# Loading the second group's weights and masks in the quantised layer's stage, and moving gamma's matmul to another bank

**Profiler page.** One profiled execution on the slowest core, in us unless ns is written; L12 is line 12 of the kernel. 1 busy time (PEld: TensorE's weight loads), 2 busy tenths in 40 slices (PEclk: granted clock), 3 DMA queues, 4 the chain that ended last, 5 costly groups with the idle time before them and its releaser, 6 DMA issues. The chain is left out here.

```text
span 2427.9 us, 34921 instructions
## 1 busy us (share of the span) xinstructions
PE 1907.2 (79%) x13155; PEld 1390.7 (57%) x13155; DVE 1343.5 (55%) x2867; ACT 940.4 (39%) x2583; POOL 407.5 (17%) x390
## 2 busy tenths in 40 slices
PE   7788787878887585045999899999998788886891
PEld 3555576767666332034567786568775666665560
DVE  6788744444354534873474542664626479457445
ACT  2122242423342124600372831564624852862232
POOL 0344410000000000413352000340001002003005
PEclk9999989998999687567999999899999899899895
DMA  5000055050500100003000000000002201001334
GB/s 177 1 0 1 1 205 206 1 206 1 206 1 1 39 0 0 0 1 115 1 2 10 9 1 1 1 1 1 1 2 60 71 17 36 1 1 35 121 107 117
DMA packets 66714, 106.73 MB, mean 44 GB/s; under 512 B 13792, under 2 KB 48823, under 8 KB 66551
## 3 DMA queue, kind: packets, MB, share of 16 engines
q1 hardware_dynamic: 63194, 96.04, 11.8%
q0 software_dynamic: 3072, 8.39, 1.1%
q10 hardware_dynamic: 288, 0.13, 0.0%
HBM read 52.20 MB, written 52.35 MB: 43 GB/s over the span
## 5 line engine op out<-in xcount | busy, mean ns | idle before, releaser
L587 ACT ACTIVATE second_P<-banks,second_most 128x120 f32<-128x120 f32 (+2 forms) x512 | 193.3, 418 | 34.7 <-DVE second_most L625 29.8
L609 POOL TENSOR_TENSOR second_P<-second_P,second_ri 128x256 f32<-128x256 f32 (+1 forms) x128 | 102.7, 828 | 184.9 <-DVE second_ri L630 184.7
L625 DVE TENSOR_REDUCE second_most<-banks 128x2 f32<-128x256 f32 (+1 forms) x192 | 104.1, 584 | 52.6 <-PE banks L513 52.5
L625 DVE TENSOR_REDUCE third_most<-banks 128x2 f32<-128x512 f32 x128 | 81.1, 684 | 90.6 <-PE banks L501 90.4
L587 ACT ACTIVATE third_P<-banks,third_most 128x256 f32<-128x256 f32 x256 | 118.4, 492 | 15.3 <-DVE third_most L625 15.3
L1774 POOL TENSOR_TENSOR sq_out<-S,q 128x512 f32<-128x512 f32 x64 | 90.5, 1421 | 182.3 <-ACT S L1756 182.3
L587 ACT ACTIVATION_READ_ACCUMULATOR second_P<-banks,second_most 128x1 f32 x512 | 118.4, 233 | 0.0
L501 PE MATMUL banks<-second_kT,second_qT 16*128 16x120 f32 (+2 forms) x1024 | 99.6, 323 | 1.3 <-issue 1.1
L208 ACT ACTIVATE second_P<-banks 128x512 f32<-128x512 f32 x24 | 14.5, 603 | 220.8 <-PE banks L199 154.5
L249 POOL TENSOR_TENSOR first_rstd<-first_mv,minus_half 128x2 f32<-128x2 f32 x32 | 22.5, 702 | 460.5 <-DVE first_mv L237 460.5
L527 PE MATMUL banks<-ident,second_P 128*128 128x128 f32 (+1 forms) x640 | 97.2, 298 | 0.0
(11 more groups left out here) (464 smaller groups left out, 4787.0 us busy)
## 6 DMA issues: line engine op xcount, KB each, us to landing
rows<-zero_rows SPq DMA_DIRECT2D x4, 9728.0 KB, 30.6
xr<-rows SPq DMA_DIRECT2D x47, 128.0 KB, 2.0
rows<-yr SPq DMA_DIRECT2D x47, 128.0 KB, 1.7
first_mask_u<-in_mask SPq DMA_DIRECT2D x16, 240.0 KB, 2.9
first_maskT_u<-in_maskT SPq DMA_DIRECT2D x8, 480.0 KB, 6.1
xT_all<-in_xT SPq DMA_DIRECT2D x4, 512.0 KB, 6.3
x_all<-in_x SPq DMA_DIRECT2D x1, 2048.0 KB, 14.1
f<-in_w2f SPq DMA_DIRECT2D x2, 1024.0 KB, 9.3
```

The costliest lines, as they stand in the source:

```text
L587: act.activation(b.P[s][:, at_j, cols], ps[:, at_j, cols], ACT.Exp, bias=b.most[s][:, at_j, n * TILES + t:n * TILES + t + 1], accum_out=b. ...
L609: pool.tensor_tensor(exps, exps, b.ri[s][:, t, head:head + 2].unsqueeze(2) .to_broadcast([P, 2, cols.stop - cols.start]), ALU.mult).then_i ...
L625: dve.tensor_reduce(dst, src, X, ALU.max, negate=True).then_inc(g(L + "_mx", s), 1)
```

**Timings so far.**

| | before |
|---|---|
| median of 3 runs | 2431.7 us (2427.06 to 2431.85) |
| time of the profiled execution | 2429.67 us |
| its span | 2427.9 us |
| PE busy | 1907.2 us, 79% of the span |
| DVE busy | 1343.5 us, 55% |
| ACT busy | 940.4 us, 39% |
| POOL busy | 407.5 us, 17% |
| mean granted TensorE clock | 0.894 of full speed |

**Task.**

```python
# quantised layer: weights in blocks of 32, activations by their largest value
x = act_qdq(x)
up = act_qdq(x @ lpbq_dequant(w_up).T)
gate = act_qdq(x @ lpbq_dequant(w_gate).T)
sig = fixed_qdq_u16(jax.nn.sigmoid(gate))
gate = act_qdq(gate * sig)
o = act_qdq(gate * up)
return o @ lpbq_dequant(w_down).T

# second group, causal attention
q = (x @ Wq), k = (x @ Wk), v = (x @ Wv)      # 16 heads, d_k 16, d_v 64
scores = where(causal, -inf, q k^T / 4);  ctx = softmax(scores) v;  return ctx @ Wo

# second group, ternary layer
def _quantize(W):
    gamma = jnp.mean(jnp.abs(W))
    return jnp.clip(jnp.round(W / (gamma + EPS)), -1.0, 1.0)
h = jax.nn.relu(jnp.einsum('bsd,fd->bsf', x, _quantize(W1)) + b1)
out = jnp.einsum('bsf,df->bsd', h, _quantize(W2)) + b2
```

**Patch.** Six loads of the second group (aqk, av, f1, f2, the causal mask and smask) have buffers of their own, allocated around both stages, and are issued in the quantised layer's first region, behind that layer's three weights. They share one semaphore, second_in, that the second group waits for. The causal mask no longer lands in a part of a stream's buffer. In the second group the context loads come first, then the remaining seven loads. Gamma's matmul moves from the head of TensorE's program to place 5, into the second bank of the last stream; the wait for gamma moves from the first sample to the fourth, and VectorE's 1/gamma from place 1 to place 5.2. At the end of the third group's streams four DMA resets, one for each semaphore, replace one over their range.

```diff
--- before.py
+++ after.py
@@ -1998,6 +1998,8 @@
     def _(sp):
         for n, name in enumerate(("w_up", "w_gate", "w_down")):
             sp.dma_start(b.wnat[n], chunked(b.dram[name])).then_inc(g("loaded", n), 16)
+        for dst, source in b.before_second:
+            sp.dma_start(dst, source).then_inc(b.second_in, 16)
         for n in range(3):
             sp.wait_ge(g("loaded", n), 16)
 
@@ -2464,6 +2466,18 @@
 LAG = 3
 
 
+def second_weights(nc, b, ctx):
+
+    sb = lambda n, shape, dt=F32: ctx.enter_context(nc.sbuf_tensor(n, shape, dt))
+    d = b.dram
+    aqk, av, f1, f2 = sb("aqk", [P, DC, 2 * D]), sb("av", [P, DC, NH * DV2]), sb("f1", [P, DC, FF2]), sb("f2", [P, FF2 // P, D])
+    sm8, causal32 = sb("sm8", [P, TILES, SK], U8), sb("causal2", [P, P])
+    b.second_weights = (aqk, av, f1, f2, sm8, causal32[:, :])
+    b.before_second = [(aqk[:, :, :], chunked(d["w2aqk"])), (av[:, :, :], chunked(d["w2av"])),
+                       (f1[:, :, :], chunked(d["w2f1"])), (f2[:, :, :], chunked(d["w2f2"])),
+                       (causal32[:, :], d["causal"]), (sm8[:, :, :], d["smask"].rearrange("(t p) k -> p t k", p=P))]
+
+
 def phase_second(nc, b):
 
     b.phase = "second"
@@ -2485,12 +2499,11 @@
         b.oT = {"L2a": b.hT, "L2x": b.xT}
         b.vw = pair("vw", [P, TILES, NH * DV2])
         b.vn = [a[:, 0:1, 0:NH * SLOT] for a in b.vw]
-        aqk, av, ao = sb("aqk", [P, DC, 2 * D]), sb("av", [P, DC, NH * DV2]), sb("ao", [P, NH * DV2 // P, D])
+        aqk, av, f1, f2, sm8, causal32 = b.second_weights
+        ao = sb("ao", [P, NH * DV2 // P, D])
         xq, xk, xv, xo = (sb(n, [P, DC, D]) for n in ("w2xq", "w2xk", "w2xv", "w2xo"))
-        f1, f2 = sb("f1", [P, DC, FF2]), sb("f2", [P, FF2 // P, D])
         b.b1, row_b2 = sb("b1", [P, FF2 // P]), sb("row_b2", [P, D])
-        causal32, b.causal = b.r[3][:, 0, 0:P], sb("causalb", [P, P], BF16)
-        sm8 = sb("sm8", [P, TILES, SK], U8)
+        b.causal = sb("causalb", [P, P], BF16)
         b.smask = sb("smask", [P, TILES, SK], BF16)
         valid, gam = sb("valid", [P, TILES]), sb("gam", [P, 2])
 
@@ -2500,11 +2513,7 @@
         h2x = Units("L2x", [(0, SK)], (1.4, 1.5, 2.8, 0, 1.1, 1, 0.6, 0.6), 1, "shared")
         b.heads = {"L2a": h2a, "L2x": h2x}
 
-        loads = [("qk", aqk[:, :, :], chunked(d["w2aqk"])), ("v", av[:, :, :], chunked(d["w2av"])),
-                 ("masks", causal32, d["causal"]),
-                 ("masks", sm8[:, :, :], d["smask"].rearrange("(t p) k -> p t k", p=P)),
-                 ("ternary", f1[:, :, :], chunked(d["w2f1"])), ("ternary", f2[:, :, :], chunked(d["w2f2"])),
-                 ("two", ao[:, :, :], chunked(d["w2ao"])), ("two", xq[:, :, :], chunked(d["w2xq"])),
+        loads = [("two", ao[:, :, :], chunked(d["w2ao"])), ("two", xq[:, :, :], chunked(d["w2xq"])),
                  ("two", xk[:, :, :], chunked(d["w2xk"])), ("two", xv[:, :, :], chunked(d["w2xv"])),
                  ("two", xo[:, :, :], chunked(d["w2xo"])), ("two", b.b1[:, :], d["b2f1"]),
                  ("two", row_b2[:, :], d["row_b2"].partition_broadcast(P))]
@@ -2526,7 +2535,7 @@
             @block.sync
             def _(sp):
                 for k, (name, dst, src) in enumerate(loads):
-                    if name == "two" and loads[k - 1][0] != "two":
+                    if k == 0:
                         for n in range(STREAMS):
                             load_context(sp, g, b, n, n)
                     sp.dma_start(dst, src).then_inc(g("in_" + name), 16)
@@ -2559,20 +2568,21 @@
                 in_order([pool_first(pool)] + [pool_program(pool, n) for n in range(NB)])
 
 
-            spot = b.ps[0][:, 1, 0:2]
+            spot = b.ps[STREAMS - 1][:, 1, 0:2]
+
+            def pe_first(pe):
+                yield 5
+                pe.wait_ge(g("sums"), 2)
+                pe.matmul(spot, lhsT=b.ones[:, :], rhs=gam[:, :], start=True, stop=True).then_inc(g("gamma"), 1)
 
             def pe_program(pe, n):
                 s, gn, at = n % STREAMS, Sample(g, n, n // STREAMS, SECOND), place(n)
-                if n == 0:
+                if n == STREAMS - 1:
                     yield at
-                    pe.wait_ge(g("sums"), 2)
-                    pe.matmul(spot, lhsT=b.ones[:, :], rhs=gam[:, :], start=True, stop=True).then_inc(g("gamma"), 1)
+                    pe.wait_ge(g("gammas"), 1)
                 yield from enter_pe(pe, gn, b, s, 0, at, "L2f_x")
-                if n == 0:
-                    pe.wait_ge(g("gammas"), 1)
                 if n < STREAMS:
-                    pe.wait_ge(g("in_qk"), landed["qk"])
-                    pe.wait_ge(g("in_v"), landed["v"])
+                    pe.wait_ge(b.second_in, 16 * len(b.before_second))
                     pe.wait_ge(g("masks"), 2)
 
                 for part in causal_pe(pe, gn, b, s, "in", at + causal):
@@ -2590,7 +2600,7 @@
 
             @block.tensor
             def _(pe):
-                in_order([pe_program(pe, n) for n in range(NB)])
+                in_order([pe_first(pe)] + [pe_program(pe, n) for n in range(NB)])
 
             def act_program(act, n):
                 s, gn, at = n % STREAMS, Sample(g, n, n // STREAMS, SECOND), place(n)
@@ -2613,14 +2623,13 @@
 
             def dve_first(dve, link):
                 yield -10
-                dve.wait_ge(g("in_masks"), landed["masks"])
+                dve.wait_ge(b.second_in, 16 * len(b.before_second))
                 dve.tensor_copy(b.causal[:, :], causal32).then_inc(g("masks"), 1)
                 dve.tensor_scalar(b.smask[:, :, :], sm8[:, :, :], -NEG, NEG, ALU.mult, ALU.add)
                 dve.tensor_reduce(valid[:, :], sm8[:, :, :], X, ALU.max).then_inc(g("masks"), 1)
-                dve.wait_ge(g("in_ternary"), landed["ternary"])
                 for n, w in enumerate((f1[:, :, :], f2[:, :, :])):
                     dve.tensor_reduce(gam[:, n:n + 1], w, XY, ALU.add, apply_absolute_value=True).then_inc(g("sums"), 1)
-                yield 1
+                yield 5.2
                 dve.wait_ge(g("gamma"), 1)
                 link(dve.tensor_scalar(gam[:, :], spot, 1.0 / (FF2 * D), EPS, ALU.mult, ALU.add))
                 dve.reciprocal(gam[:, :], gam[:, :]).then_inc(g("gammas"), 1)
@@ -2763,7 +2772,8 @@
                 in_order([pool_first(pool)] + [pool_program(pool, n) for n in range(NB)])
                 for s in range(STREAMS):
                     pool.wait_ge(scattered[s], 16 * TILES * TOP * NB // STREAMS)
-                pool.dma_reset(range_of(scattered))
+                for sem in scattered:
+                    pool.dma_reset(range_of([sem]))
 
             def pe_program(pe, n):
                 s, gn, at = n % STREAMS, Sample(g, n, n // STREAMS, THIRD), place(n)
@@ -2858,15 +2868,19 @@
         b.ps = [b.pst[:, 4 * s:4 * s + 4, :] for s in range(SB)]
         b.first_in = ctx.enter_context(nc.semaphore("first_in"))
         b.zeroed = ctx.enter_context(nc.semaphore("zeroed"))
+        b.second_in = ctx.enter_context(nc.semaphore("second_in"))
         with ExitStack() as first:
             first_weights(nc, b, first)
             phase_state(nc, b)
             if phases > 1:
                 phase_first(nc, b)
-        if phases > 2:
-            phase_quantised(nc, b)
+        with ExitStack() as second:
+            if phases > 2:
+                second_weights(nc, b, second)
+                phase_quantised(nc, b)
+            if phases > 3:
+                phase_second(nc, b)
         if phases > 3:
-            phase_second(nc, b)
             phase_third(nc, b, out)
         else:
             def show(g, block):
```

**Outcome.** New time over old: 0.9931, so faster.

| | before | after |
|---|---|---|
| median | 2430.65 us, 9 runs (2425.32 to 2441.51) | 2414.7 us, 9 runs (2408.56 to 2420.49) |
| ratio, 95% interval | | 0.9931 [0.9913, 0.995] |
| span of the profiled execution | 2427.9 us | 2413.7 us |
| mean granted TensorE clock | 0.894 | 0.896 |

The changed kernel is faster by 0.7%, some 17 us by the ratio, with an interval from 12 to 21 us. The ratio is not exactly the quotient of the two medians, which is 0.9934. The medians lie 16 us apart and the two profiled executions 14.2 us. The forecast was 2415.7 us.

A forecast was written before the change was run, and what follows sets the result against it. The prediction took TensorE, busy 452 of 480 us in the second group's long stretch, to bound that stage. From 2431.7 us it took 18 gained at the entry and added 2 of costs: 2415.7 us, between 2410 and 2424.

The forecast's parts named there:

- The gain at the entry: Second group's entry: with weights already there, transposes start at about 1120.4, first projection at about 1122.3; 18 us gained.
- the masks at 0.9 us: Second group's entry: the masks take 0.9 us and fall inside the 1.87 us from transposes to first projection.
- Gamma off the path: Second group: gamma's matmul, behind two streams' projections, waits for nothing; result some 6 us earlier, GpSimd has 12 us spare.
- Carried to the end: Second group's long stretch: TensorE, busy 452 of 480 us, bounds the stage, so an earlier start moves everything behind it.
- the way to a slower kernel: Second group's long stretch: granted clock 0.97 becomes 0.93, costing 19 us; with w_up 5 us late, about 2438 us; slower 0.03.
- The 2 us taken off the gain: Whole kernel: about 1 us for w_up and about 1 us for added semaphore clears and four resets.
- a later w_up: Quantised layer: w_up, taken up by VectorE at 802.96, has 3.6 MB behind its load; about 1 us lost.
- semaphore clears and four resets instead of one: Added semaphore clears and four resets in place of one: about 1 us lost, not readable from a row.

**Why the prediction was right.**

- **The main cause.** The kernel is faster because TensorE starts the second group's first projection 2.42 us after the stage's entry instead of 20.13 us: 17.71 us are gone from the entry. Two waits made up those 20 us, and each was tested alone. With only gamma's matmul (it adds up the mean by which the ternary weights are scaled) moved out of the head of TensorE's program, the projection came 7.86 us after the entry, then held by the masks' transfer, and the kernel ran at 0.9957 [0.9936, 0.9977] of the time before. With only the loads moved ahead, it came 9.08 us after the entry, then held by VectorE's sums for gamma, and the kernel ran at 0.9955 [0.9938, 0.9972]. With both it ran at 0.9931 [0.9913, 0.995]. The intervals overlap; it is the three distances at the entry that tell the parts apart.
- **The gain at the entry.** I forecast 18 us, by keeping the old 1.87 us between the transposes and the first projection behind a start at once. It was 17.71 us. The distance was 2.24 us, since the projection waited 1.12 us for VectorE's masks. I had put the masks at 0.9 us from the old rows and inside the rest; beside GpSimd's memset the conversions took 1.81 and 1.79 us. That step missed, by 0.36 us: with the memsets held back until the masks were done, the distance was 1.88 us.
- **Gamma off the path.** I forecast that gamma's matmul would wait for nothing behind two streams' projections, and that GpSimd's quantising would end 12 us before GpSimd's next work. The matmul's row has no wait, and the spare time is 12.46 us. TensorE's first use of the quantised weights comes some 237 us after they are done.
- **Carried to the end.** TensorE is busy over 452 of 480 us of the second group's long middle stretch, and I took it that an earlier start would move everything behind it. From the first projection to the third group's entry it was 678.98 us before and 679.56 us after, and from there to the end 605.96 and 606.10 us. I had named as the way to a slower kernel that a shorter rest of TensorE could lower the granted clock in that stretch. It did not: 0.97 both times.
- **The 2 us taken off the gain did not exist.** I took off 1 us for a later w_up, the first of the quantised layer's weights. VectorE began on it 0.19 us after it had begun the step ahead (0.16 us long), against 0.20 us before; no wait for a transfer stood there. With the six loads behind, w_up, w_gate and w_down landed in 5.3, 7.2 and 8.5 us, against 5.3, 7.1 and 8.4 us. I took off another 1 us for semaphore clears and four resets instead of one. From the quantised layer's last copy to the entry it is 1.05 us both times, and from the third group's last normalisation to the first matmul of the experts' stage 43.62 us before and 43.67 us after. Without this term the sum would have been 2414.0 us by the measured 17.71 us, against a measured 2414.7 us: a difference far inside what single medians scatter, so the time alone could not have told the term from nothing. That the forecast, 2415.7 us, came within 1 us of the measured median is in part luck: it started from 2431.7 us, the median of three runs, where nine runs gave 2430.65, and 2430.65 - 17.71 = 2412.9 us lies 1.8 us on the other side.
- **What the profiled pair adds.** The profiled executions of the two kernels differ by 14.2 us, not 17.7. Of the rest, 0.73 us came before any changed instruction, 0.7 us behind the first projection, and 2.0 us lie in the quantised layer, where the new loads run. No run shows these 2.0 us to be the loads' cost: the stretch up to the last up and gate matmul took 153.15 us in a kernel without loads there and 150.36 us in one with all of them. The same first 24 matmuls took 11.96 to 13.56 us in six executions; the granted clock rose from 0.50 to full 2.9 us into them where they took 11.99 us and 6.1 us into them where they took 13.56 us.
- **Traffic beside compute.** The six loads move 3.8 MB by the profile's sizes (I had said 3.6). They arrive while VectorE quantises the layer's weights, and VectorE's steps took what they did before. The Trainium skill, "SBUF — State Buffer", section "Who interferes with whom", says that transfers never contend with a compute engine. The trace agrees, with the step that takes the largest value of each block at 1.75 us both times.

**What to carry to other kernels.**

When an engine waits at a stage's entry, write down every chain that ends there and when each would release it alone. Here one was worth 12.3 us alone, the other 11.0 us, and both 17.7 us: the gain of both together is neither the larger of the two nor their sum. A one-off computation such as a scale for weights that are used much later belongs behind the first work of the streams, not at the head of an engine's program. And where one profiled execution seems to show a cost of 2 us in another stage, compare that stage over several kernels, with and without the suspect: here it moved by 2.8 us by itself.

**What the runs showed of the hardware.**

VectorE's two small conversions into bfloat16 took 0.23 and 0.28 us by themselves and 1.81 and 1.79 us when they came just behind the start of a GpSimd memset of about 1.8 us. In the changed kernel they ended at 1124.88 and 1125.01, and the memset, 1.80 us long from 1123.00, at 1124.80. The next memset, from 1124.75, took 2.01 us where the others took 1.80. Reductions did not suffer: the two sums took 4.46 us beside the memsets and 4.48 us with none. The Trainium skill, "SBUF — State Buffer", section "Who interferes with whom", states that casts, copies and tensor_scalar can, when their operands meet its conditions, enter a mode that needs the port pair shared with GpSimd, that whichever is issued first holds it for its whole instruction, and that reductions never contend on this chip. The three pairs of durations agree. With the conversions first, nothing was lost on either engine: they took 0.23 and 0.28 us, and the four memsets 7.04 us instead of 7.24.

A prefetch can hold its issuing engine. Behind seven large loads in its queue, the issue of the 64 KB causal mask kept SyncE for 7.29 us; at the old place, behind two loads, it took 0.47 us, and 2.94 us with the six loads issued later by themselves. Here VectorE's work beside it took no longer, but another load that SyncE had to issue in those 7 us would have come late.

Identical code ahead of the quantised layer took from 794.34 to 801.13 us in the six profiled executions. That spread of 6.8 us is more than a third of the gain that was measured, which is why the many timed runs, and not a pair of traces, carry the verdict.
